# Rows of the attention head stacks placed five partitions apart

### Which function is being tuned?

```python
q = einsum('oc,bct->bot', Wq, layernorm(x)) + bq      # b=8, o=128, t=256
k = einsum('oc,bcs->bos', Wk, ctx) + bk
v = einsum('oc,bcs->bos', Wv, ctx) + bv
q, k, v = (z.reshape(b, 16, 8, 256) for z in (q, k, v))
mask = tmask[:, :, :, None] * smask[:, :, None, :]
dot = mask * einsum('bhdt,bhds->bhts', q, k) / sqrt(8) - (1 - mask) * 1e6
out = einsum('bhts,bhds->bhdt', softmax(dot) * mask, v)
x = x + tanh(g_xattn) * out.reshape(b, 128, 256)
x = x + tanh(g_ffn) * moe(layernorm(x))               # 64 experts, top 6 of 1024 tokens, and a shared one
```

### What was edited?

The 36 rows of a stack go to partitions 0, 5, ..., 85 and 1, 6, ..., 86 instead of 0 to 17 and 18 to 35, for Q and K alike. Transfers, bytes and DRAM sources are the same; the zeroed 96 partitions and the matmuls are the same.

```diff
-    SROWS = 2 * PART
+    LANES = 5
+    SROWS = PART * LANES
...
-                sp.dma_start(flatq[0:PART, :], qp).then_inc(use, 16)
-                sp.dma_start(flatq[PART:SROWS, :], qp).then_inc(use, 16)
-                sp.dma_start(flatk[0:PART, :], kp).then_inc(use, 16)
-                sp.dma_start(flatk[PART:PART + HD1, :], kp[HD1:PART, :]).then_inc(use, 16)
-                sp.dma_start(flatk[PART + HD1:SROWS, :], kp[0:HD1, :]).then_inc(use, 16)
+                sp.dma_start(flatq[0:SROWS:LANES, :], qp).then_inc(use, 16)
+                sp.dma_start(flatq[1:SROWS:LANES, :], qp).then_inc(use, 16)
+                sp.dma_start(flatk[0:SROWS:LANES, :], kp).then_inc(use, 16)
+                sp.dma_start(flatk[1:HD1 * LANES:LANES, :], kp[HD1:PART, :]).then_inc(use, 16)
+                sp.dma_start(flatk[HD1 * LANES + 1:SROWS:LANES, :], kp[0:HD1, :]).then_inc(use, 16)
```

### What does the profiler show before the change?

The page is one execution under the profiler, slowest core; times in us unless marked ns, Lnnn a source line. Parts: engine busy times, 40 slices in busy tenths (PEclk is TensorE's granted clock), DMA queues, the critical chain, the costliest instruction groups (busy, mean ns, idle before and its releaser), DMA issues.

```text
span 454.7 us, 8205 instructions
## 1 busy us (share of the span) xinstructions
PE 360.5 (79%) x2339; PEld 267.7 (59%) x2339; DVE 239.6 (53%) x664; ACT 178.9 (39%) x350; POOL 185.9 (41%) x248
## 2 busy tenths in 40 slices
PE   0741857969698989899985778999998999999345
PEld 0231646646475656665534347987777887888234
DVE  7631863746557768684354744443443444444165
ACT  4140103624444545555540101554544454554143
POOL 7321820010407483846767721544443444444300
PEclk9975655996959899999998989999999999999858
DMA  6465753787606252440164221999999999997195
GB/s 255 100 196 145 190 154 127 238 230 234 163 22 149 58 140 66 116 156 29 72 196 156 100 82 47 255 262 280 270 254 260 283 287 274 276 280 212 55 421 190
DMA packets 44922, 82.77 MB, mean 182 GB/s; under 512 B 7757, under 2 KB 33174, under 8 KB 43934
## 3 DMA queue, kind: packets, MB, share of 16 engines
q1 hardware_dynamic: 30110, 60.39, 48.5%
q0 software_dynamic: 5568, 13.16, 9.2%
q10 hardware_dynamic: 9216, 8.87, 6.4%
HBM read 54.33 MB, written 30.06 MB: 186 GB/s over the span
## 4 chain that ended last, share of the span: by engine, by line
DMA 38%; PE 38%; DVE 8%; SPq 7%; issue 4%; POOL 3%; ACT 1%; DVEq 0%; POOLq 0%; ACTq 0%
DMA k_st<-k_parts 15%; DMA rows<-slots 13%; PE score L1204 6%; PE score L1102 5%; PE b L1085 5%; PE b L1118 4%; PE score L1213 3%; DMA y<-routed 3%; PE b L1213 3%; DMA q_parts<-low 2%; PE b L1050 2%; SPq L354 2%; PE b L1194 2%; DMA q_st<-nm 2%; DVE x_sb L995 1%
## 5 line engine op out<-in xcount | busy, mean ns | idle before, releaser
L860 DVE TENSOR_REDUCE mx<-b 128x2 f32<-128x512 f32 x128 | 85.1, 686 | 49.9 <-PE b L1085 49.0
L568 POOL DMA_INDIRECT routed<-y_sb,s_idx x66 | 64.1, 972 | 89.4 <-ACT y_sb L699 70.6
L1085 PE MATMUL b<-k_st,q_st 96*128 96x256 f32 x256 | 70.2, 374 | 30.6 <-DMA k_st<-k_parts 25.9
L674 ACT ACTIVATE probs<-score 128x1024 f32<-128x1024 f32 x64 | 65.3, 1023 | 65.7 <-PE score L1102 65.5
L1085 PEld LDWEIGHTS b<-k_st,q_st 96*128 96x128 f32 x256 | 47.8, 236 | 54.4 <-DMA k_st<-k_parts 27.7
L1204 PE MATMUL score<-xe,w_sb 128*88 128x128 f32 x528 | 68.7, 273 | 1.2 <-ACT xe L686 1.2
L1204 PEld LDWEIGHTS score<-xe,w_sb 128*88 128x88 f32 x528 | 63.8, 156 | 7.2 <-issue 1.6
L969 DVE SCALAR_TENSOR_TENSOR hs<-th,score 88x256 f32<-88x256 f32 x66 | 27.5, 417 | 74.6 <-ACT th L693 72.1
L544 POOL DMA_INDIRECT slots<-xn,slot_u x48 | 47.7, 994 | 34.2 <-DVE slot_u L819 18.4
L1102 PE MATMUL score<-q_st,k_st 98*128 98x256 f32 x256 | 48.5, 319 | 4.6 <-DMA q_st<-nm 4.6
L1102 PEld LDWEIGHTS score<-q_st,k_st 98*128 98x128 f32 x256 | 41.1, 221 | 6.7 <-DMA q_st<-nm 4.9
(11 more groups left out here) (169 smaller groups left out, 430.0 us busy)
## 6 DMA issues: line engine op xcount, KB each, us to landing
w_sb<-in_w_a SPq DMA_DIRECT2D x66, 324.0 KB, 5.7
rows<-slots SPq DMA_DIRECT2D x66, 134.0 KB, 6.6
slots<-prod ACTq DMA_DIRECT2D x16, 536.0 KB, 5.7
y<-routed SPq DMA_DIRECT2D x8, 768.0 KB, 9.1
q_st<-q_parts SPq DMA_DIRECT2D x16, 288.0 KB
w_sb<-in_w_b SPq DMA_DIRECT2D x66, 44.0 KB, 7.5
k_st<-k_parts SPq DMA_DIRECT2D x8, 288.0 KB
k_st<-k_parts SPq DMA_DIRECT2D x16, 144.0 KB
```

Source lines behind the costliest of these rows:

```text
L568: pool.indirect_dma_start(out=routed, out_offset=bass.IndirectOffsetOnAxis(ap=s_idx[:, e.r:e.r + 1], axis=0), in_=y_sb[:, e.r % 4, :], in_ ...
L674: act.activation(probs[:, p % 4, 0:1024], score[p % 2][:, :], ACT.Exp, scale=1.0 / ROOT).then_inc(exp_done, 1)
L860: dve.tensor_reduce(mx[:, b % 2, :, h], bank[a % 2].rearrange("p (c s) -> p c s", c=TC), AX.X, ALU.max).then_inc(max_done, 1)
L1085: last = mm(bank[a % 2][:, c * T:(c + 1) * T], q_st[b % 3][0:AROWS, h, c * P:(c + 1) * P], k_st[b % 3][0:AROWS, h, :], start=True, stop=True)
```

### How long did it take before?

| | |
|---|---|
| time, median of 3 runs | 455.13 us (454.14 to 456.4) |
| profiled execution | 456.64 us, span 454.7 us |
| TensorE matmul busy | 360.5 us (79%) |
| VectorE busy | 239.6 us (53%) |
| ScalarE busy | 178.9 us (39%) |
| GpSimd busy | 185.9 us (41%) |
| chain that ended last | DMA 38%, TensorE 38%, VectorE 8% |
| of it, loads `k_st<-k_parts` | 15% |

### Did it help?

Faster: a run takes 6.9% less time than it did.

The changed kernel takes 427.82 us (median of 4 runs, 422.85 to 432.12) against 455.76 us for the kernel before (median of 4, 454.14 to 457.42). The ratio is 0.9306, with a 95% interval of 0.9228 to 0.9383. Two of the four runs after, 430.26 and 432.12 us, count as slow (over 1.5% above the fastest run of the kernel), and every ratio in this document is taken over fast runs alone, while the medians are of all runs. The profiled execution took 425.39 us, with a span of 423.5 us.

A forecast was written before the change was run, and what follows sets the result against it. The prediction took the attention stage to be bound by the head-stack loads. It summed 455 - 20 (stack waits) - 3 (maxima) - 3 (first stack) + 4 (new waits) = 433 us, with a range of 424 to 445 us.

The forecast's parts named there:

- That the loads bind the attention: Attention stage: loads of the head stacks bound it; TensorE waited seven times for one, 25.9 us in all.
- where the rows land, not the bytes, sets their time: Stack loads: 36 neighbouring destination partitions probably set the time; 1,152 KB moved at about 100 GB/s.
- DMA engines that look half busy: Later stack loads: engines only about half busy on the profile page, so bytes alone do not set the load time.
- The sum's own terms: Whole kernel: 20 us of stack waits, 3 for maxima and 3 for the first stack go, 4 of new waits come.
- A load of 7.5 us instead of 11.4: Each stack load: 3.9 us less, taken between bounds of 11.4 us (unchanged) and 6.1 us (as fast as x).
- The reason, as the prediction took it from a map: SBUF write ports: port 0 takes eight of 36 rows before, and no port more than four after.
- Waits for the stacks: TensorE in the attention: 2.5 to 4 us fall away each time, about 20 us of the 25.9.
- the first stack: The stack loaded before any score: it comes about 3 us sooner.
- The maxima queued behind a load: Small transfer of maxima behind a stack load, 8.53 us before: it comes about 3 us sooner.
- New waits of 4 us: Attention: maxima on VectorE, exponentials and writes of blank slots sharing the DMA engines give new waits of about 4 us.
- The slower side: Seven stack loads: smaller pieces or fewer DMA engines make each about 1.5 us longer, about 465 us; chance of slower 0.04.

### Why the prediction held, and which steps did not

The main cause: with its rows five partitions apart, a stack is written faster, row by row. A row of 16 KB took 1.18 us with the 36 rows side by side and 0.79 us with them five apart. The load, from first to last packet, fell from 9.9 to 12.2 us to 6.7 to 7.7 us, and TensorE's wait for stacks from 25.9 to 8.1 us. The time fell from 455.76 to 427.82 us. Two kernels that differ only in the step between the rows show that the placement does it: eight apart, it took 458.92 us; nine apart, 433.17 us, on a chip where the kernel before took 461.05.

Why the placement matters is inferred, as the trace names neither the engine nor the partition of a packet. Nine DMA engines carry a load, as its packets are read. If each takes its rows in order, then side by side they met two by two in the same group of partitions at the same time (a group being four neighbours and the four that lie 32 further on, by the map named below); eight apart keeps eight of the nine in pairs throughout, nine apart none, and five apart still has one or two pairs in a long transfer.

Point by point:

- That the loads bind the attention, and that where the rows land, not the bytes, sets their time: right. The bytes and the transfers are the same after. That the rows were neighbours was not it, as rows eight apart were as slow. And DMA engines that look half busy show less than the prediction took from them: only nine of 16 carry a load, and these had 6.6 to 8.4 packets in flight all the while. What fell was the time of a packet.
- The time, 433 us with a range of 424 to 445: 427.82 lies inside, 5 us below the likeliest value. That is in part luck. The sum's own terms, forecast at 22 us, came to about 18; the rest of the 31.2 us between the two profiled spans is about 9 us of the clock, which the sum left out, and 4.6 us behind the attention.
- A load of 7.5 us instead of 11.4: right in size. The two loads left on the chain that ended last took 7.12 and 9.15 us from the issue of their last transfer.
- The reason, as the prediction took it from a map: no group receives more than four rows after, instead of eight. This step failed. With the rows at 0 to 17 and 64 to 81 no group receives more than four either, and the kernel took 454.09 us (460.42 before, same chip). What counts, as far as the runs go, is which engines write to a group at the same time. The Trainium skill, page "SBUF — State Buffer", section "Door 1: The DMA port swizzle", puts partitions p and p + 32 on one port, and p + 64 on another. Most runs agree: two apart, just two of nine engines were slow, by their order those at 0 to 3 and 32 to 35; eight apart was slow, nine apart fast. Two findings do not fit it: rows four apart, where by that order pairs share their ports throughout, took 0.86 us a packet and 431.93 us, and eight apart the ninth engine, alone on its port, was at first as slow as the others (0.9 to 1.28 us a packet). So the exact groups stay open. The same section gives about 27 GB/s for a port; the fastest packets took 0.61 us here, which is 16,384 bytes / 0.61 us = 26.9 GB/s.
- Waits for the stacks: about 20 us of 25.9 were forecast to go, and 3 us more for the first stack. 17.8 us went in all, and that includes the first stack's 3.6, which the sum had counted twice.
- The maxima queued behind a load: 3 us sooner forecast. Their transfer took 3.6 us less (8.53 to 4.92 us), but TensorE's wait for them fell only from 4.6 to 3.5 us.
- New waits of 4 us: little came of them. TensorE's matmuls waited 3.6 us for VectorE's maxima before and 4.6 after.
- The sum had no term for the clock. Before, TensorE ran 27.3 us at 1.2 GHz behind four waits for stacks; after, none there. From the first product with a stack to the last the change gained 23.4 us (185.7 to 162.3). TensorE was idle 14.3 us less, nearly all of it waits for stacks, and the same matmuls kept it busy 9.1 us less (159.7 to 150.6), with 61 us of that stretch at 1.2 GHz before and 36 after. That the 9.1 us are the clock's is supported by a kernel with extra matmuls in four of the waits and the loads left slow: the clock stayed at 2.4 GHz behind these waits, its own matmuls took about 151 us, and the kernel 446.95 us, against 453.45 before on its chip. The Trainium skill, page "TensorE: Matmul & The Clock Gate", section "HAM oscillation — how this bites in real kernels", describes waits for a transfer that leave the next stretch cold each time; the trace agrees, with the granted clock at 0.50 from 101 to 110 us behind an idle time of 4.50 us.
- The slower side (smaller pieces, or fewer engines, 465 us) did not come: packets stay at 16 KB, and as many are in flight. Yet something of it was there: issue became slower, as told below.

The 4.6 us behind the attention are not explained by the change: kernels with slow loads were as short there.

### What carries over to other kernels?

In these runs a load to few partitions was paced by where its rows lay, not by bytes alone. Look whether the packets of one size take a multiple of the fastest one, here 1.18 us against 0.61. If they do, spread the rows so that engines working at once write to different groups, and try more than one step: four, five and nine were fast here, two and eight slow. Zero rows between the data cost nothing here, since the contraction was already padded to 96 rows. And a wait on the path of TensorE is worth more than its idle time when the granted clock is low behind it: here 9.1 us of busy time went beside 14.3 us of idle time.

### What did the runs show that was not expected?

Issuing a transfer whose destination rows are not neighbours took SyncE more than twice as long. The queue's timeline for one batch before (start us, us, line):

```profile
155.99 0.32 SPq L380 DMA_DIRECT2D q_st<-q_parts  x1
156.35 0.32 SPq L381 DMA_DIRECT2D k_st<-k_parts  x1
```

and after:

```profile
134.40 0.73 SPq L381 DMA_DIRECT2D q_st<-q_parts  x1
135.18 0.68 SPq L382 DMA_DIRECT2D k_st<-k_parts  x1
```

The issue of the five transfers so takes 3.7 us instead of 1.8, which the shorter load more than pays. One issue took 0.68 to 0.76 us as a rule at steps of two, four, five, eight and nine, and about 0.3 us with the two blocks of neighbours. The other surprise is that rows four apart were nearly as good as five (431.93 us, where the kernel before took 453.45), though by the reading above pairs of engines share their groups there. That they take turns was not tried.
